# A mixture-of-experts kernel with its token routing rewritten

## The diff under test

The token pass multiplies raw tokens by router weights from which each column's mean has been taken, so that the mean of a token drops out and its deviation only scales the logits; all loads are issued at once. The two choices are counted together; second choices take slots from the last one downwards, into a table of their own, and a slot that has a first choice keeps it. The one-hot tiles are laid out as adjacent pairs of 16-bit elements, and the product with the tile number moves from GpSimd to VectorE. The gates are computed after the third one-hot step. The first expert's weights are loaded in the token pass for the first experts, the copy of x into the accumulator is issued at its end, and the low parts of the weights are made on GpSimd after the first gather is issued instead of during the slot arithmetic.

```diff
...
             nc.vector.tensor_copy(c["dummy_row"][:], iota_dm[:].rearrange("p e c -> p (e c)"))
-            nc.vector.tensor_copy(c["before"][:], tri[:])
-            nc.vector.memset(c["ones"][:], 1.0)
+            nc.vector.tensor_scalar(c["upto"][0][:], tri[:], 1.0, None, ALU.subtract)
...
+            for b in range(NB):
+                sp.dma_start(xb[:, b * TPB:(b + 1) * TPB, :], xv[b]).then_inc(x_in[b], 16)
+            sp.dma_start(w["wg_raw"][:], w_gate[0].rearrange("(k p) f -> p k f", p=P)).then_inc(w["wraw_in"], 16)
+            sp.dma_start(w["wd_raw"][:], w_down[0].rearrange("(m p) d -> p m d", p=P)).then_inc(w["wraw_in"], 16)
...
+            def turned(b):
+                if b >= 2:
+                    act.wait_ge(e_done, b - 1)
+                act.wait_ge(t_done, b + 1)
+                nc.scalar.copy(xt[b % 2][:], ps_t[b % 2][:]).then_inc(xt_ready, 1)
...
+            act.dma_start(c["wg"][:, :, 0:E], c["wg_dram"].rearrange("(k p) e -> p k e", p=P)).then_inc(wg_in, 16)
+            for i in range(NB + 2):
+                if i < NB:
+                    turned(i)
+                if 1 <= i <= NB:
+                    by_expert(i - 1)
+                if i >= 2:
+                    logits(i - 2)
+                if i == NB - 1:
+                    act.dma_start(acc[0:T].rearrange("(a b) d -> a (b d)", a=P),
+                                  x.rearrange("(a b) d -> a (b d)", a=P)).then_inc(c["acc_set"], 16)
+                    act.dma_start(acc[T:T + CAP].rearrange("(a b) d -> a (b d)", a=P),
+                                  x[0:CAP].rearrange("(a b) d -> a (b d)", a=P)).then_inc(c["acc_set"], 16)
+            act.wait_ge(ve_ready, 1)
+            nc.scalar.activation(sd[:], sd[:], ACT.Sqrt).then_inc(sd_ready, 1)
...
+            nc.vector.memset(ones[:], 1.0).then_inc(ones_set, 1)
+            dve.wait_ge(summed, 1)
+            for k in range(KD):
+                last = nc.vector.scalar_tensor_tensor(wgc[:, k, :], ps_e[0][:, 0:32], -1.0 / D, c["wg"][:, k, :],
+                                                      ALU.mult, ALU.add)
+            last.then_inc(centred, 1)
+            for b in range(NB):
+                dve.wait_ge(x_in[b], 16)
+                tiles = range(b * TPB, (b + 1) * TPB)
+                ch.link(statistics(nc, xb, stats, tiles))
+                for i in tiles:
+                    last = nc.vector.bn_aggr(mv[:, i, :], stats[:, i, :])
+            ch.link(last)
+            nc.vector.tensor_scalar(sd[:], mv[:, :, 1], EPS, None, ALU.add).then_inc(ve_ready, 1)
+            nc.vector.tensor_copy(c["mean"][:].rearrange("p n t -> p (n t)"), mv[:, :, 0])
+            dve.wait_ge(sd_ready, 1)
+            nc.vector.reciprocal(c["rstd"][:].rearrange("p n t -> p (n t)"), sd[:])
...
+            def turn(b):
+                pe.wait_ge(x_in[b], 16)
+                if b >= 2:
+                    pe.wait_ge(xt_ready, b - 1)
+                for t in range(TPB):
+                    for k in range(KD):
+                        last = nc.tensor.transpose(ps_t[b % 2][:, k, t * P:(t + 1) * P],
+                                                   xb[:, b * TPB + t, k * P:(k + 1) * P], c["ident"][:])
+                last.then_inc(t_done, 1)
+            def by_expert(b):
+                if b >= 2:
+                    pe.wait_ge(lt_ready, b - 1)
+                pe.wait_ge(xt_ready, b + 1)
+                logits_by_expert(nc, wgc, ps_e[b % 2][:, 0:P], xt[b % 2]).then_inc(e_done, 1)
...
+            pe.wait_ge(ones_set, 1)
+            for k in range(KD):
+                last = nc.tensor.matmul(ps_e[0][:, 0:32], ones[:], c["wg"][:, k, :], start=(k == 0), stop=(k == KD - 1))
+            last.then_inc(summed, 1)
+            for i in range(NB + 2):
+                if i < NB:
+                    turn(i)
+                if i == 1:
+                    pe.wait_ge(centred, 1)
+                if 1 <= i <= NB:
+                    by_expert(i - 1)
+                if i >= 2:
+                    logits(i - 2)
...
-                for n, (raw, name) in enumerate(zip(next_raw, "qkvo")):
-                    pool.wait_ge(next_hi, n + 1)
-                    nc.gpsimd.tensor_tensor(c["w_lo"][name][:], raw[:], c["w_hi"][name][:].bitcast(F32), ALU.subtract)
...
-                for n in range(NH):
-                    pool.wait_ge(matched, n + 1)
-                    tiles = slice(n % (NH // 2) * TPH, (n % (NH // 2) + 1) * TPH)
-                    nc.gpsimd.tensor_tensor(oha[n % NOH][:, :, 0, :], eqa[n % NOH][:],
-                                            c["tile_id"][:, tiles].unsqueeze(2).to_broadcast([P, TPH, P]),
-                                            ALU.mult).then_inc(hot_tile, 1)
...
+                    taken = mask[:, i].rearrange("p e t -> p t e")
+                    nc.vector.tensor_tensor(taken, sc[:], over_e(rk[i]), ALU.is_equal).then_inc(mask_ready, 1)
+                    dve.wait_ge(mask_ready, i + 1)
...
+                    nc.vector.tensor_tensor_scan(upto[:, i].rearrange("p e t -> p (e t)"),
+                                                 c["restart"][:].rearrange("p e t -> p (e t)"),
+                                                 mask[:, i].rearrange("p e t -> p (e t)"), 0.0, ALU.mult,
+                                                 ALU.add).then_inc(scanned, 1)
                 for i in range(2):
+                    last = nc.vector.tensor_scalar(first[:, i], rk[i][:], -float(CAP), float(E * CAP + i * (CAP - 1)),
+                                                   ALU.mult, ALU.add)
+                ch.link(last)
+                dve.wait_ge(counted, 2)
+                flat = lambda a: a[:].rearrange("p i e t -> p (i e t)")
+                ch.link(nc.vector.tensor_tensor(flat(held), flat(mask), ps_at[:].rearrange("p i n -> p (i n)"), ALU.mult))
+                ch.link(nc.vector.tensor_reduce(at[:], held[:].rearrange("p i e t -> p i t e"), AX_X, ALU.add))
+                nc.vector.tensor_scalar(over[:, 0], at[:, 0], float(CAP), 2.0 * NSLOT, ALU.is_ge, ALU.mult)
+                ch.link(nc.vector.tensor_scalar(over[:, 1], at[:, 1], -float(CAP), 2.0 * NSLOT, ALU.is_le, ALU.mult))
+                ch.link(nc.vector.tensor_tensor(at[:], at[:], first[:], ALU.add))
+                ch.link(nc.vector.tensor_tensor(at[:], over[:], at[:], ALU.add))
+                ch.link(nc.vector.tensor_copy(sloti[:], at[:]))
+                nc.vector.tensor_scalar(ai[:], sloti[:], 7, None, ALU.arith_shift_right)
+                ch.link(nc.vector.tensor_scalar(bi[:], sloti[:], P - 1, None, ALU.bitwise_and))
+                nc.vector.tensor_copy(cola[:], ai[:])
+                ch.link(nc.vector.tensor_copy(colb[:], bi[:]))
...
+                tile_id = c["tile_id"][:].unsqueeze(1).to_broadcast([P, 2, NT])
                 for n in range(NH):
-                    i, s = n // (NH // 2), n % NOH
-                    tiles = slice(n % (NH // 2) * TPH, (n % (NH // 2) + 1) * TPH)
-                    over_cols = lambda a: a[:, tiles].unsqueeze(2).to_broadcast(hot_shape)
+                    s = n % NOH
                     if n >= NOH:
                         dve.wait_ge(placed, n - NOH + 1)
-                    nc.vector.tensor_tensor(eqa[s][:], iota, over_cols(cola[i]), ALU.is_equal).then_inc(matched, 1)
-                    nc.vector.tensor_tensor(ohb[s][:], iota, over_cols(colb[i]), ALU.is_equal).then_inc(hot, 1)
+                    nc.vector.tensor_tensor(eqa[s][:], iota, of_step(cola, n), ALU.is_equal).then_inc(matched, 1)
+                    nc.vector.tensor_tensor(ohb[s][:], iota, of_step(colb, n), ALU.is_equal).then_inc(hot, 1)
+                    dve.wait_ge(matched, n + 1)
+                    nc.vector.tensor_tensor(oha[s][:, 0], eqa[s][:], of_step(tile_id, n), ALU.mult).then_inc(hot_tile, 1)
+                    if n == NOH - 1:
+                        for i in range(2):
+                            nc.vector.tensor_scalar(meta[:, :, 2 + i], rk[i][:], -1.0, float(E), ALU.mult, ALU.add)
+                        dve.wait_ge(z_ready, 1)
+                        ch.link(nc.vector.reciprocal(g1[:], z[:]))
+                        ch.link(nc.vector.tensor_tensor(g2[:], g2[:], g1[:], ALU.mult))
+                        ch.link(nc.vector.tensor_tensor(dn[:], g1[:], g2[:], ALU.add))
+                        ch.link(nc.vector.tensor_scalar(dn[:], dn[:], 1e-9, None, ALU.max))
+                        ch.link(nc.vector.reciprocal(d2[:], dn[:]))
+                        ch.link(nc.vector.tensor_scalar(d2[:], d2[:], 0.5, None, ALU.mult))
+                        ch.link(nc.vector.tensor_tensor(meta[:, :, 0], g1[:], d2[:], ALU.mult))
+                        nc.vector.tensor_tensor(meta[:, :, 1], g2[:], d2[:], ALU.mult).then_inc(gates_ready, 1)
...
+                ch.link(nc.vector.scalar_tensor_tensor(tabs[:], parts[:, :, 0, :], float(P), parts[:, :, 1, :],
                                                        ALU.mult, ALU.add))
```

(132 more changed lines are left out.)

231 lines of the change are left out of this document (65 added, 166 removed).

## The computation

```python
x = x + 0.5 * ffn(layernorm(x))          # x: 8 x 1024 x 256 f32, T = 8192 tokens
x = x + attention(layernorm(x))          # 16 heads, causal, decayed by gamma ** position
x = x + 0.5 * ffn(layernorm(x))

def ffn(tokens):                         # E = 8 experts, F = 1024, C = 2 * T // E = 2048 slots each
    logits = tokens @ wg;  gates = softmax(logits)
    idx1 = argmax(logits); idx2 = argmax(logits without idx1)
    g1, g2 = the two gates / max(g1 + g2, 1e-9)
    loc1 = number of earlier tokens whose first choice is the same expert
    loc2 = number of earlier tokens with the same second choice + all first choices of that expert
    keep1, keep2 = loc1 < C, loc2 < C    # a token over the capacity is dropped
    disp[e] = the kept tokens of expert e, in their slots
    eo[e] = gelu(disp[e] @ w_gate[e]) @ w_down[e]
    return g1 * keep1 * eo[slot1] + g2 * keep2 * eo[slot2]
```

## Where the time went without the edit

| | us |
|---|---|
| time, median of 3 | 2501.3 |
| span of the profiled execution | 2500.2 |
| TensorE, VectorE, GpSimd, ScalarE busy | 2204.4, 1572.0, 1262.3, 796.8 |
| token pass: 8 statistics, 8 aggregates, 8 normalisations on VectorE | 2.71, 0.64, 2.67 |
| token pass: 16 transposes at full clock, at half clock | 1.97, 3.67 |
| second routing: first instruction, first one-hot compare, last table instruction | 1612.7, 1645.9, 1714.0 |
| wait of TensorE for GpSimd before the one-hot matmuls, both routings | 116.7 |
| first experts: gather issued, first expert matmul | 182.98, 200.54 |

### Its profile

How to read it: one execution, slowest core, us unless ns; L and a number is a source line. 1 busy time by engine, 2 the same in 40 slices (tenths; PEclk the granted TensorE clock), 3 DMA queues, 4 the chain that set the end, 5 groups by cost and what they waited for, 6 DMA issues and landing times. The chain is left out here.

```text
span 2500.2 us, 42766 instructions
## 1 busy us (share of the span) xinstructions
PE 2204.4 (88%) x15549; PEld 1902.0 (76%) x15549; DVE 1572.0 (63%) x3191; ACT 796.8 (32%) x1516; POOL 1262.3 (50%) x1183
## 2 busy tenths in 40 slices
PE   4248999999999994899999999725999999999997
PEld 3127999999999993777777777514999999999996
DVE  7884656656656654667767766695555555555554
ACT  3222323323323322333333333322233233233232
POOL 4565666666666664333433333364444444544444
PEclk8558999999999996999999999856999999999998
DMA  4462323323323322222322322321233233233333
GB/s 135 54 191 52 79 44 79 80 45 79 79 45 80 78 44 53 68 64 65 81 70 61 79 72 61 94 2 60 41 78 77 48 78 76 49 78 76 48 78 42
DMA packets 154529, 172.73 MB, mean 69 GB/s; under 512 B 40928, under 2 KB 134368, under 8 KB 154336
## 3 DMA queue, kind: packets, MB, share of 16 engines
q0 software_dynamic: 61760, 97.21, 20.9%
q1 hardware_dynamic: 92736, 75.10, 11.6%
HBM read 103.73 MB, written 62.20 MB: 66 GB/s over the span
## 5 line engine op out<-in xcount | busy, mean ns | idle before, releaser
L709 DVE CAST f_gh<-f_gelu 128x512 fp32r<-128x512 f32 x514 | 242.4, 472 | 614.3 <-ACT f_gelu L668 610.1
L668 ACT ACTIVATE f_gelu<-f_ps_up 128x512 f32<-128x512 f32 x514 | 307.7, 599 | 974.2 <-PE f_ps_up L71 974.2
L69 PE MATMUL f_ps_out<-f_wdh,f_gh 128*128 128x256 f32 x2048 | 576.1, 281 | 0.2 <-DVE f_gl L64 0.2
L71 PE MATMUL f_ps_out<-f_wdl,f_gh 128*128 128x256 f32 x2048 | 574.2, 280 | 0.0
L70 PE MATMUL f_ps_out<-f_wdh,f_gl 128*128 128x256 f32 x2048 | 572.7, 280 | 0.0
L69 PE MATMUL f_ps_up<-f_xh,f_wgh 128*128 128x512 f32 x1028 | 414.2, 403 | 5.7 <-DVE f_xl L64 5.7
L71 PE MATMUL f_ps_up<-f_xl,f_wgh 128*128 128x512 f32 x1028 | 408.3, 397 | 0.0
L70 PE MATMUL f_ps_up<-f_xh,f_wgl 128*128 128x512 f32 x1028 | 407.6, 396 | 0.0
L69 PEld LDWEIGHTS f_ps_out<-f_wdh,f_gh 128*128 128x128 f32 x2048 | 384.6, 188 | 28.7 <-DVE f_gl L64 6.5
L70 PEld LDWEIGHTS f_ps_out<-f_wdh,f_gl 128*128 128x128 f32 x2048 | 385.1, 188 | 23.3
L71 PEld LDWEIGHTS f_ps_out<-f_wdl,f_gh 128*128 128x128 f32 x2048 | 385.9, 188 | 0.0
(11 more groups left out here) (235 smaller groups left out, 3667.5 us busy)
## 6 DMA issues: line engine op xcount, KB each, us to landing
f_wg_raw<-in_w_gate SPq DMA_DIRECT2D x18, 1024.0 KB, 4.9
f_wd_raw<-in_w_down SPq DMA_DIRECT2D x18, 1024.0 KB, 8.6
a_qd<-a_q SPq DMA_DIRECT2D x512, 32.0 KB, 2.0
a_xb<-after_moe POOLq DMA_DIRECT2D x18, 512.0 KB, 4.6
out_rows<-a_x POOLq DMA_DIRECT2D x17, 512.0 KB, 5.1
dispatch_rows<-a_xn POOLq DMA_DIRECT2D x17, 512.0 KB, 3.8
r_x<-in_x SPq DMA_DIRECT2D x8, 1024.0 KB, 6.9
f_xg<-in_x,f_idx_row POOLq DMA_INDIRECT x136, 2.8
```

What stands on the lines that cost most here:

```text
L69: nc.tensor.matmul(out, ah, bh, start=first, stop=False)
L71: return nc.tensor.matmul(out, ah, bl, start=False, stop=final)
L668: nc.scalar.activation(g[s][:], ps_up[s][:], ACT.Gelu).then_inc(g_ready, 1)
L709: nc.vector.tensor_copy(gh[s][:], g[s][:]).then_inc(gh_ready, 1)
```

## Timing with the edit

Change in run time: -4.7%.

| | before | after |
|---|---|---|
| time, median of 4, us | 2502.24 | 2383.37 |
| ratio, 95% interval | | 0.9528 (0.9514 to 0.9541) |
| fastest and slowest of the 4, us | 2499.3, 2503.65 | 2381.83, 2384.01 |
| span of the profiled execution, us | 2500.2 | 2380.3 |
| TensorE, VectorE, GpSimd busy, us | 2204.4, 1572.0, 1262.3 | 2168.9, 1457.7, 1174.1 |

The account below looks back on a forecast made before the run. The prediction took VectorE and the chain between engines to bound every part the change touches. Its terms summed as 2501 - 24 - 28 - 60 + 8 = 2397 us; it predicted 2398, 8 times in 10 between 2376 and 2440.

Parts of the forecast that it names:

- The one-hot steps, -30 us twice: In both routings, three VectorE passes of 0.6 us make a 2.05 us step; sixteen steps and gates take 35 us for 65.
- The token pass, -24 us: At the kernel's start, VectorE loses the normalisation and TensorE no longer waits for it: 47 us instead of 71.5.
- The slot arithmetic, -15 and -13 us: In the two routings, one count, both choices in one pass and GpSimd idle leave some 20 us of 35.6.
- GpSimd pays, +8 us: Subtractions around the second and third gathers make the first experts' second block come late: plus 8 us.
- The two ways to the other side: In the one-hot steps, pairs double a pass, 2563 us; or pairs bring nothing, 3.7 us a step, about 2452 us.

## Looking back

### Why the prediction was right

The time came out at 2383.4 us; 2398 was forecast (the terms add up to 2397), with 2376 to 2440 as the range. The main cause of the gain is the one-hot steps: their two stretches became 65 of the 119 us shorter. A step fell from 3.97 to 1.81 us because its 16-bit tiles lie in adjacent pairs (a VectorE pass is issued every 0.60 us, and every 1.13 us with the pairs undone, which cost 52.6 us) and because GpSimd no longer multiplies beside VectorE (putting that back cost 37.8 us). In the first routing the gain also needed the accumulator copy out of the way: with the one-hot part alone in the kernel before, the kernel took 2449.4 us, 51.9 us less, and 17.5 us of what the steps saved went into a new wait for that copy.

- **The one-hot steps, -30 us twice: right in mechanism, a little small.** The stretches gave -32.6 and -32.7, with the gates' arithmetic moved into them (2.8 us each; 2.5 was forecast). A pass of 0.6 us was estimated as half of 1.21, and it starts every 0.60 us; a step was put at 2.05 us with handoffs and takes 1.81. The Trainium skill ("VectorE: DVE Perf Modes", "Mode 2×_1P — pack two bf16 into one 32-bit read") says that two 16-bit values per cycle need unit step; the 1.13 and 0.60 us agree. The matmuls of a step were put at 1.87 us, beside the passes; in most steps they took 1.07. With 1.81 us a step and 1.87 us of matmuls at half clock, TensorE ran without a pause from 81.65 us on at a granted clock of 0.50, and from 87.65 us the clock was 1.00. With the pairs undone, or the product back on GpSimd, it waited 1.54 or 1.03 us in each step, and the clock stayed at 0.50 for the whole stretch. VectorE bounds the step either way.
- **The token pass, -24 us: right, measured -27.8.** The step was that TensorE no longer waits for VectorE's normalisation. From the third of the 16 blocks on TensorE hardly waits and takes 1.71 us a block, where 2.2 was assumed; the first two blocks are slower. With the old token pass put back alone the kernel took 32.0 us more, 28 of them in this stage. What is taken away at the start is not taken back later.
- **The slot arithmetic, -15 and -13 us: right in sum, -14.1 and -11.7, but three things were lumped together.** 2.4 us of each is the gates' arithmetic, which was done elsewhere. GpSimd idle beside VectorE is worth 3.9 and 3.8 as far as a run shows: that much came back when its sixteen subtractions were put beside the new slot arithmetic (the whole kernel took 12.7 us more, also from the stretches behind). The rest, 7.8 and 5.5, is left for one count instead of two chained ones and, in the first routing, for four larger subtractions that went too; it was not measured by itself. The new mask, written across the layout in 16 bits, takes 2.4 us where compare and cast took 0.69 and 0.43; that gave back some 2.7 us a routing.
- **GpSimd pays, +8 us: near in size, but the mechanism failed.** The forecast said that the second block of rows would come late behind the subtractions. The rows came in time. What GpSimd's subtractions cost was time on VectorE: the normalisation of the first rows took 2.96 us beside them instead of 1.38, which accounts for 1.6 of the 1.7 us by which the way to the first matmul grew (with the sixteen back in the routing it took 1.38 again, but the rows came 1.6 us later, so this part is read from the trace and not shown by a run); and one cast took 5.78 us instead of 0.43 beside the last four, so that TensorE waited 4.4 us and then ran at half clock for a while. With these four moved to VectorE's idle time before the first rows, TensorE did not wait at all and the first experts took 5.4 us less, though the second gather came at the same place. 1.7 and 5.4 are 7.1 us, so that the number 8 is near is luck. In the table it shows as +1.7 and +2.4 only, because the first experts also gained 2.9 us by something that was not foreseen (the last point).
- **The two ways to the other side did not come.** The pair layout neither doubled a pass nor left it as it was. The second of them had 3.7 us a step and 2452 us; with the pairs undone a step took 3.41 us and the kernel 2435.9 us.
- **What was left out:** the last stretch is 4.8 us shorter. 1.4 us of it lie between the first gather and the first matmul (13.4 and 12.0 us). The second experts' matmuls, from the start of the first to the start of the last, take 750.7 us for 753.8 before, without any wait of TensorE to explain it. They take 750.4 to 751.2 in all variants of the new kernel and 753.9 with the one-hot part alone in the old one, so the 3 us come with the rest of the change. The first experts gained as much: with the stall above removed they took 769.7 us for 772.6 before. Which part of the change brings these 3 us a stage is open.

### What to carry to other kernels

A step that two engines share can cost the sum of their times: before giving VectorE's neighbour a share of the work, look whether the duration of the same instruction changes with what GpSimd does beside it. Work moved "off the path" to GpSimd is best put where VectorE has nothing to do: here one VectorE instruction waited out a whole run of it. A forecast that adds up can hold two errors: here an unforeseen cost and an unforeseen gain hid each other in one stretch, and only a run without the cost showed both. And when the longest stretch of a stage is shortened, look up what else had been finishing inside it: here a copy of 32 us had 16 us to spare, and half of a saving of 35 us was lost where that copy stayed in its place.

### What the runs showed of the hardware

- **GpSimd's elementwise work holds up some VectorE instructions, for one GpSimd instruction or for a whole run of them.** A cast from SBUF to SBUF took 5.78 us instead of 0.43 beside four subtractions, and 5.42 to 5.76 us in the four variants that kept these; a 128x8 instruction took 5.90 us beside a run of eight; a compare of two 16-bit tiles took 2.38 instead of 0.68. Small instructions of 0.2 to 0.3 us took 0.63 to 0.76 beside subtractions of 0.73 us, one each. A reduction took 1.90 and 1.87 us, with and without. The Trainium skill ("GPSIMD Engine Reference", "1. Specifications") says that the two engines share the way to SBUF and contend with instructions that read two SBUF inputs or use both ports; which of these were held agrees with it. That one instruction may wait for several GpSimd instructions in a row is what the traces add.
- **The same code can meet this or not.** The 128x8 instruction came in the middle of the sixteen subtractions in two kernels with the same code at that place. It took 5.90 us in one and 0.50 in the other, and the way from the gather to the first matmul was 5.4 us longer.
- **It goes the other way too.** Beside VectorE's new mask of 2.46 us an addition of 128x256 elements on GpSimd took 2.23 us; before the change the same addition took 0.72.
- **A strided 16-bit output is dear.** The same compare of 128x512 elements took 0.69 us with a contiguous 32-bit output and 2.44 us when it wrote 16-bit elements across the layout, with no GpSimd instruction beside it. Width and stride of the output changed together; no run parts them.
- **TensorE's granted clock followed its waiting in these steps.** It was 0.50 through the stretches with a wait of 1.03 or 1.54 us in each step, and rose to 1.00 where TensorE had run without a pause at 0.50. It was 0.50 again behind a wait of 4.4 us in the first experts.
